# Placing edge values in a counting sort: five of eight chunks scattered to DRAM by indirect DMA, three placed by one-hot matmuls

**Trace summary.** One profiled execution on the slowest core, in us unless ns is written; L12 is line 12 of the kernel. 1 busy time (PEld: TensorE's weight loads), 2 busy tenths in 40 slices (PEclk: granted clock), 3 DMA queues, 4 the chain that ended last, 5 costly groups with the idle time before them and its releaser, 6 DMA issues. The chain is left out here.

```text
span 9845.1 us, 143183 instructions
## 1 busy us (share of the span) xinstructions
PE 6139.6 (62%) x34036; PEld 4343.3 (44%) x34036; DVE 6268.3 (64%) x19166; ACT 4402.6 (45%) x12341; POOL 6599.2 (67%) x6616
## 2 busy tenths in 40 slices
PE   3776367668887566666767677777775444343335
PEld 2444244444454455554444444555544333333335
DVE  7999799968888555545656568999985222211113
ACT  6886688733333233333333324444443333233332
POOL 3998389847777477763777706666655777667773
PEclk6898589877777555558777689999997555555557
DMA  0222132244445222232444526666662222311112
GB/s 14 74 74 71 36 74 74 64 113 128 128 129 123 65 55 54 54 48 84 128 128 129 122 88 172 174 172 173 173 161 67 53 53 53 46 30 27 27 27 38
DMA packets 464024, 861.90 MB, mean 88 GB/s; under 512 B 143184, under 2 KB 204036, under 8 KB 463108
## 3 DMA queue, kind: packets, MB, share of 16 engines
q0 software_dynamic: 226304, 550.69, 24.1%
q1 hardware_dynamic: 236932, 302.17, 10.8%
HBM read 800.28 MB, written 52.14 MB: 87 GB/s over the span
## 5 line engine op out<-in xcount | busy, mean ns | idle before, releaser
L1031 POOL DMA_INDIRECT all_Y<-table,all_row x3328 | 3276.3, 984 | 1496.6 <-issue 1040.9
L1463 POOL DMA_INDIRECT all_Y<-table,all_row x1664 | 1571.1, 944 | 547.6 <-issue 506.3
L557 POOL TENSOR_SCALAR all_acc<-all_Y,all_acc 128x128 f16<-128x128 f16 x1176 | 1318.6, 1133 | 232.7 <-DVE all_acc L492 156.0
L1239 DVE TENSOR_TENSOR all_Y<-all_Y 128x512 f32<-128x512 f32 (+1 forms) x1560 | 945.8, 606 | 187.3 <-issue 61.7
L1077 PE MATMUL be_ps_u<-all_Y,be_onehot 128*128 128x258 f32 x1664 | 678.9, 570 | 300.3 <-DVE all_acc L1251 300.0
L1479 PE MATMUL g1e_ps_u<-all_Y,g1e_onehot 128*128 128x128 f32 x1664 | 428.6, 439 | 631.1 <-DMA all_Y<-table,all_row 476.6
L1479 PE MATMUL g2e_ps_u<-all_Y,g2e_onehot 128*128 128x64 f32 x1664 | 406.5, 426 | 653.1 <-DMA all_Y<-table,all_row 604.4
L1507 DVE TENSOR_TENSOR all_acc<-all_acc,g1e_ps_u 128x128 f32 x832 | 238.9, 287 | 822.9 <-PE g1e_ps_u L1479 716.4
L1077 PE MATMUL a1e_ps_u<-all_Y,a1e_onehot 128*128 128x264 f32 x1664 | 745.1, 577 | 25.2 <-DVE all_acc L1251 22.9
L1507 DVE TENSOR_TENSOR all_acc<-all_acc,g2e_ps_u 128x64 f32 x832 | 183.6, 221 | 878.1 <-PE g2e_ps_u L1479 771.4
L1479 PEld LDWEIGHTS g2e_ps_u<-all_Y,g2e_onehot 128*128 128x128 f32 x1664 | 370.4, 328 | 689.1 <-issue 360.1
(11 more groups left out here) (520 smaller groups left out, 14766.6 us busy)
## 6 DMA issues: line engine op xcount, KB each, us to landing
all_Y<-table,all_row POOLq DMA_INDIRECT x4992, 2.5
all_Y<-lows SPq DMA_DIRECT2D x196, 256.0 KB
all_Y<-codes SPq DMA_DIRECT2D x196, 256.0 KB
a1e_place_row<-places_dst SPq DMA_DIRECT2D x104, 256.0 KB
a2e_place_row<-places_dst SPq DMA_DIRECT2D x104, 256.0 KB
be_place_row<-places_src SPq DMA_DIRECT2D x104, 256.0 KB
te_place_row<-places_src SPq DMA_DIRECT2D x104, 256.0 KB, 3.7
te_flags<-flags_src SPq DMA_DIRECT2D x832, 6.0 KB
```

Source lines behind the costliest of these rows:

```text
L557: pool.tensor_scalar(row1[b][:, k, :], lane16[:, 0:P], row[b][:, k:k + 1], other_t[:, t * 8 + k:t * 8 + k + 1], ALU.is_equal, ALU.mult).th ...
L1031: pool.indirect_dma_start(out=rows[:, r, k, :], out_offset=None, in_=table, in_offset=bass.IndirectOffsetOnAxis(ap=order.row[:, t * 8 + k: ...
L1239: dve.tensor_tensor(out[:, :, :, 0:C], rows[:, r, ks, value_c0:value_c0 + HC].rearrange("p k (h n) -> p k h n", h=H), bc(out[:, :, :, C:C ...
L1463: pool.indirect_dma_start(out=rows[:, r, k, :], out_offset=None, in_=table, in_offset=bass.IndirectOffsetOnAxis(ap=order.row[:, t * 8 + k: ...
```

**Starting point.**

| what | value |
|---|---|
| median of 3 runs | 9848.4 us (9845.28 to 9850.57) |
| the profiled execution's own time | 9847.32 us |
| its span | 9845.1 us |
| busy over the span: TensorE, VectorE, ScalarE, GpSimd | 62%, 64%, 45%, 67% |
| mean granted TensorE clock | 0.708 of full speed |
| ranking by `src`, first to last placing matmul | 252.8 to 955.9 us |
| granted clock in it | 0.91 |
| GpSimd's row marks, both sorts | 1176 operations, 1318.6 us busy, 246.0 to 1948.9 us |
| placing matmuls, both sorts | 3136, 695.1 us busy |

**Reference program.**

```python
def reference(x, src, dst, ...):
    edge_index = jnp.stack([src, dst])
    x = _layernorm(x + _L0_gnn_ref(x, edge_index, ...), axis=-1)   # attention, two layers, sums by dst
    x = _layernorm(x + _L1_gnn_ref(x, ..., edge_index, 6250), axis=-1)   # attention, sums by src
    x = _layernorm(x + _L2_gnn_ref(x, src, dst, ...), axis=-1)     # softmax attention, sums by src
    x = _layernorm(x + _L3_gnn_ref(x, edge_index, ...), axis=-1)   # two normalized convolutions, sums by dst
    return x
```

**Modification.** In the ranking, VectorE also writes the slots of the first five chunks of each batch as integers. GpSimd makes no marks any more: for each of these five chunks it issues an indirect DMA that writes 128 values of 4 bytes to their slots in a DRAM tensor `spots`, which is filled with zeros at the start of the sort. Chunks 5 to 7 are placed by two marks and a matmul as before, both marks by VectorE. After the last batch the DRAM tensor is read back by columns, and seven matmuls with the identity transpose it and add it to the two PSUM banks. The second sort does the same with the same tensor, filled with zeros again.

```diff
--- before.py
+++ after.py
@@ -179,8 +179,8 @@
         lane_i = in_acc.take(NSLOT, dt=I32)
         code_f = [x.rearrange("p b e -> p (b e)").bitcast(F16).rearrange("p (b e) -> p b e", e=P) for x in code]
         ps = [[m.ps(f"ps{q}{h}", [P, 512]) for h in range(2)] for q in range(4)]
-        s_empty, s_loaded, s_low, s_code, s_wide, s_step, s_turned, s_copied, s_stored, s_made = (m.sem(x) for x in (
-            "empty", "loaded", "low", "code", "wide", "step", "turned", "copied", "stored", "made"))
+        s_empty, s_loaded, s_low, s_code, s_wide, s_step, s_turned, s_copied, s_stored, s_made, s_blank = (m.sem(x) for x in (
+            "empty", "loaded", "low", "code", "wide", "step", "turned", "copied", "stored", "made", "blank"))
         with nc.Block() as block:
             @block.sync
             def _(sp):
@@ -192,16 +192,19 @@
                     sp.dma_start(r[E // P - whole:E // P - whole + 1, whole // P, 0:E % P], d[E // P * P:E].rearrange("(p e) -> p e", p=1)).then_inc(s_loaded, 16)
                 if early is not None:
                     early(sp)
+                sp.wait_ge(s_blank, 1)
+                sp.dma_start(spots.rearrange("(p n) a -> p (n a)", p=P), place).then_inc(s_stored, 16)
                 sp.wait_ge(s_low, 1)
                 sp.dma_start(lows.rearrange("(b p) e -> p b e", p=P), low).then_inc(s_stored, 16)
                 sp.wait_ge(s_code, 2)
                 sp.dma_start(codes.rearrange("(b p) e -> p b e", p=P), code_f[0]).then_inc(s_stored, 16)
-                sp.wait_ge(s_stored, 32)
+                sp.wait_ge(s_stored, 48)
 
             @block.gpsimd
             def _(pool):
                 pool.memset(raw[0], (WIN + 1) * P - 1).then_inc(s_empty, 1)
                 pool.memset(raw[1], -CODE).then_inc(s_empty, 1)
+                pool.memset(place, 0.0).then_inc(s_blank, 1)
                 link = Link(pool, s_made)
                 link(pool.iota(lane_i, pattern=[[1, NSLOT]], base=0, channel_multiplier=0))
                 link(pool.tensor_copy(lane16, lane_i))
@@ -391,6 +394,8 @@
         m = Memory(nc, stack, f"rank_{name}")
         in_acc = Region(acc)
         in_y.used = free_y
+        SCATTERED = 5
+        PLACED = 8 - SCATTERED
         low_row = [in_y.take(8 * P, dt=F16) for _ in range(2)]
         code_row = [in_y.take(8 * P, dt=F16) for _ in range(2)]
         turned = [in_y.take(8 * P, dt=F16) for _ in range(2)]
@@ -407,8 +412,10 @@
         scaled = in_acc.take(8)
         column = [in_acc.take(8) for _ in range(2)]
         row = [in_acc.take(8) for _ in range(2)]
-        row1 = [in_acc.take(8, P, dt=F16) for _ in range(2)]
-        column1 = [in_acc.take(8, NSLOT, dt=F16) for _ in range(2)]
+        row1 = [in_acc.take(PLACED, P, dt=F16) for _ in range(2)]
+        column1 = [in_acc.take(PLACED, NSLOT, dt=F16) for _ in range(2)]
+        spot = in_acc.take(NB * SCATTERED, dt=I32)
+        found = in_acc.take(SB, P)
         ps_r = [m.ps(f"ps_r{b}", [P, 512]) for b in range(2)]
         ps_g = [m.ps(f"ps_g{b}", [P, 512]) for b in range(2)]
         ps_p = [m.ps(f"ps_p{h}", [P, 512]) for h in range(2)]
@@ -417,9 +424,11 @@
         s_turned, s_earlier, s_same, s_marks, s_prefix, s_ahead, s_total, s_high, s_base, s_start, s_picked, s_started, s_slot, s_scaled, s_column, s_row, s_hot, s_placed = (
             m.sem(x) for x in ("turned", "earlier", "same", "marks", "prefix", "ahead", "total", "high", "base", "start", "picked", "started", "slot",
                                "scaled", "column", "row", "hot", "placed"))
-        s_step, s_passed, s_away, s_low, s_valued, s_passed_pool, s_spaced, s_unlike, s_own = (
-            m.sem(x) for x in ("step", "passed", "away", "low", "valued", "passed_pool", "spaced", "unlike", "own"))
-        BY_POOL = 6
+        s_step, s_passed, s_away, s_low, s_spaced, s_unlike, s_spot, s_scattered, s_found = (
+            m.sem(x) for x in ("step", "passed", "away", "low", "spaced", "unlike", "spot", "scattered", "found"))
+        full = NSLOT // P
+
+        assert NC - PLACED <= E // P
 
         def batches(eng, step):
             for t in range(NB):
@@ -445,6 +454,10 @@
                         sp.dma_start(to, frm[bass.ds(t * 8, 8), :].rearrange("k e -> (k e)").rearrange("(a n) -> a n", a=1).to_broadcast([P, 8 * P])).then_inc(s_rows[b], 16)
 
                 batches(sp, fetch)
+                sp.wait_ge(s_scattered, 16 * SCATTERED * NB)
+                by_chunk = spots.rearrange("(c p) a -> c (p a)", p=P)
+                sp.dma_start(found[:, 0:full, :], by_chunk[0:full * P, :].rearrange("(b c) p -> c b p", c=P)).then_inc(s_found, 16)
+                sp.dma_start(found[0:NSLOT - full * P, full, :], by_chunk[full * P:NSLOT, :]).then_inc(s_found, 16)
 
             @block.vector
             def _(dve):
@@ -479,6 +492,7 @@
                     if now:
                         dve.wait_ge(s_slot, t + 1)
                         dve.tensor_scalar(scaled, slot, 1.0 / P, -0.5 + 0.5 / P, ALU.mult, ALU.add).then_inc(s_scaled, 1)
+                        dve.tensor_copy(spot[:, t * SCATTERED:(t + 1) * SCATTERED], slot[:, 0:SCATTERED]).then_inc(s_spot, 1)
                     if then:
                         dve.wait_ge(s_unlike, u * 8 + 8)
                         wait(dve, s_earlier, u - 1)
@@ -488,21 +502,20 @@
                         dve.wait_ge(s_scaled, t + 1)
                         dve.tensor_scalar(column[b], scaled, MAGIC, -MAGIC, ALU.add, ALU.add).then_inc(s_column, 1)
                         dve.wait_ge(s_column, t + 1)
-                        wait(dve, s_valued, t * BY_POOL - BY_POOL)
                         dve.scalar_tensor_tensor(row[b], column[b], -float(P), slot, ALU.mult, ALU.add).then_inc(s_row, 1)
-                        for k in range(8):
-                            wait(dve, s_placed, t * 8 + (k - 15))
-                            dve.tensor_scalar(column1[b][:, k, :], lane16, column[b][:, k:k + 1], None, ALU.is_equal).then_inc(s_hot, 1)
-                            if k == 0:
+                        for j in range(PLACED):
+                            k = SCATTERED + j
+                            wait(dve, s_placed, (t - 2) * PLACED + j + 1)
+                            dve.tensor_scalar(column1[b][:, j, :], lane16, column[b][:, k:k + 1], None, ALU.is_equal)
+                            if j == 0:
                                 dve.wait_ge(s_row, t + 1)
-                            if k >= BY_POOL:
-                                dve.tensor_scalar(row1[b][:, k, :], lane16[:, 0:P], row[b][:, k:k + 1], other_t[:, t * 8 + k:t * 8 + k + 1],
-                                                  ALU.is_equal, ALU.mult).then_inc(s_own, 1)
+                            dve.tensor_scalar(row1[b][:, j, :], lane16[:, 0:P], row[b][:, k:k + 1], other_t[:, t * 8 + k:t * 8 + k + 1],
+                                              ALU.is_equal, ALU.mult).then_inc(s_hot, 1)
 
                 dve.tensor_scalar(spaced_t, code_t, 1024.0, None, ALU.mult).then_inc(s_spaced, 1)
                 step(-1, 1)
                 batches(dve, step)
-                dve.wait_ge(s_placed, NC)
+                dve.wait_ge(s_placed, NB * PLACED + 1)
                 link = Link(dve, s_step)
                 for (a0, a1), ps in zip(cuts(), ps_p):
                     link(dve.tensor_copy(value16[:, a0:a1], ps[:, 0:a1 - a0]))
@@ -549,15 +562,13 @@
 
             @block.gpsimd
             def _(pool):
-                def step(t, b):
-                    apart(pool, s_row, t + 1, s_passed_pool)
-                    for k in range(BY_POOL):
-                        if t * 8 + (k - 15) > 0:
-                            apart(pool, s_placed, t * 8 + (k - 15), s_passed_pool)
-                        pool.tensor_scalar(row1[b][:, k, :], lane16[:, 0:P], row[b][:, k:k + 1], other_t[:, t * 8 + k:t * 8 + k + 1],
-                                           ALU.is_equal, ALU.mult).then_inc(s_valued, 1)
-
-                batches(pool, step)
+                for t in range(NB):
+                    pool.wait_ge(s_spot, t + 1)
+                    for k in range(SCATTERED):
+                        pool.indirect_dma_start(
+                            out=spots, out_offset=bass.IndirectOffsetOnAxis(ap=spot[:, t * SCATTERED + k:t * SCATTERED + k + 1], axis=0),
+                            in_=other_t[:, t * 8 + k:t * 8 + k + 1], in_offset=None,
+                        ).then_inc(s_scattered, 16)
 
             @block.tensor
             def _(pe):
@@ -591,27 +602,23 @@
                         last = pe.matmul(ps_e[n][:, k:k + 1], same[n][:, k, :], ones16[:, 0:1], start=True, stop=True)
                     last.then_inc(s_earlier, 1)
 
-                def put(t, b, k):
-                    pe.wait_ge(s_hot, t * 8 + (k + 1))
-                    if k < BY_POOL:
-                        pe.wait_ge(s_valued, t * BY_POOL + (k + 1))
-                    else:
-                        pe.wait_ge(s_own, t * (8 - BY_POOL) + (k - BY_POOL + 1))
```

(32 more changed lines are left out.)

**Outcome.** Slower: a run takes 1.4% more time than it did.

With the change the kernel takes 9982.8 us (median of 6 runs, 9973.42 to 10010.23), beside 9847.8 us before (median of 6 as well): ratio 1.0143, 95% interval 1.0128 to 1.0159. The forecast was 9785 us.

The account below looks back on a forecast made before the run. GpSimd's indirect DMAs were to bound the ranking at 6.75 us a batch, 41 us less a sort, minus 8 us at the end; two sorts gain 66 us, giving 9785 us, range 9690 to 9930.

Parts of the forecast that it names:

- 1.5 us a batch from VectorE: Ranking, VectorE: five of eight wide column marks go, a row mark and small copy come; 5.7 us a batch left.
- ScalarE's 6.1 us: Ranking loop: ScalarE idles 1.04 us a batch before its copy, so it can't go below about 6.1 us.
- GpSimd's pace: Ranking: GpSimd loses six marks, gains five indirect DMAs a batch, 6.75 us with stretch, 0.42 us less than now.
- 1.35 us a scatter: GpSimd in the ranking: 1.25 us per indirect DMA plus an estimated 0.1 us of stretch each.
- 8 us behind the last one: End of each ranking: last landing, reading back and seven transposes, about 8 us.
- Two sorts gain 2 x (41 - 8) = 66 us: Both rankings: each gains 41 us on GpSimd's batches and pays 8 us at the end; 66 us in total.
- a gather's row: Profile row of an indirect DMA in an edge stage, repeating every 1.25 us, taken as each scatter's price.
- The scatters have no partner to wait for: Ranking: scatters wait for no partner, so GpSimd's backlog alone sets the end, with about 8 us behind it.
- The other side of the forecast, 9960 us: Ranking: marks stretch scatters to 1.6 us in the loop, ending it 47 us late; chance of slower 0.30.
- a stretch of about 0.1 us: GpSimd in the ranking: VectorE's seven 16-bit operations a batch stretch each indirect DMA by an estimated 0.1 us.
- a 4-byte write might hold the queue: Scatters' DMA queue: no profile row prices a scattered 4-byte write, which could also hold the queue; no size given.

**Why the prediction was wrong.**

The main cause of the measured outcome: in the second sort, whose edges come in the order of its key, the 128 four-byte writes of one scatter fall next to each other in DRAM, and there they collide. The fetches of the next rows, on the same DMA engines, then take 339 ns a packet on average instead of 116, 2040 of their packets over 1 us where none did, and arrive late; ScalarE and VectorE stand still for 241 and 117 us. That ranking grew by 159 us. With only the layout of the DRAM tensor changed, neighbouring slots 3328 bytes apart, and the read-back to match, it fell from 864 to 683 us, and the kernel went from 1.4% slower than before to 0.4% faster (ratio 0.9964, 0.9950 to 0.9978). With the second sort put back to marks alone, the kernel took 9812.2 us beside 9830.5 us (0.9979, 0.9970 to 0.9989): the first sort's part of the change is a gain.

- VectorE and ScalarE. The forecast took 1.5 us a batch from VectorE and put the floor of the loop at ScalarE's 6.1 us. Right: the first sort's loop ran at 6.02 us a batch, with ScalarE almost never idle.
- GpSimd's pace. The forecast made its backlog the end of the ranking, at 1.35 us a scatter, with 8 us behind the last one. The mechanism was right: GpSimd went on for some 83 us after the loop. The scatters took (925.0 - 245.6) / 490 = 1.39 us each, 18 us more in all, and the rest 9 us, 1 us more; they began 7 us before the first placing matmul. So the first sort won 22 us where 33 were forecast.
- The step that failed is "Two sorts gain 2 x (41 - 8) = 66 us": it gave the second sort the same 33 us as the first. It read the cost of a scatter from a gather's row and took it to be the same for any addresses. The diff is the same for both sorts; the addresses aren't. The first won 22 us, the second lost 159. (The forecast's sum gives 9848.4 - 66 = 9782 us, not 9785; nothing hangs on it.)
- "The scatters have no partner to wait for." True of semaphores: no engine waited for a scatter inside the loop. But they share the DMA engines with the row fetches, and those have partners.
- The other side of the forecast, 9960 us, came near the measured time by luck, with a wrong mechanism. It had VectorE's marks stretch each scatter on GpSimd to 1.6 us. In the second loop a scatter took GpSimd 1.04 us, in the first 1.08 us, and 0.96 us where VectorE was silent: a stretch of about 0.1 us, as estimated. The Trainium skill, "SBUF — State Buffer", section "SBUF: two separate sides", says that VectorE in a two-port mode keeps GpSimd from writing descriptors. The 0.1 us agrees in direction, and it isn't where the time went. The forecast's remark that a 4-byte write might hold the queue pointed to the right place, but without a time.

Three observations bear the cause out. Scatters to fixed addresses 4 bytes apart brought the loss into the first sort (753 us instead of 590 for the loop). Fixed addresses 32, 64 and 512 bytes apart, and slots 3328 bytes apart, all gave loops of 587 to 589 us. And by themselves, with no fetch running, scatters to the slots of the second sort landed after 6.6 us, those of the first after 2.1 us. The first of the former, with nothing else in flight, already took 6.9 us, so the delay begins within one scatter.

The Trainium skill, "DMA: Bandwidth & Descriptors", section "Specifications", says that a transfer under 512 bytes is done as a read-modify-write. That writes into one place then wait for each other would fit the collision; no run here shows that it is the reason. Sharing 512 bytes is not enough by itself: 64 bytes apart, eight writes share them, and no fetch packet took over 1 us; 32 bytes apart 58 packets did, 4 bytes apart 1695. Not settled: whether the writes collide in the DMA engines or at the memory; whether the distance of neighbours counts or the stretch that a whole scatter covers, as the runs changed both together (512 bytes at 4 bytes apart, 4 KB at 32 bytes apart); and why the real slots of the second sort (837 us) are worse than fixed ones 4 bytes apart (753 us).

**What to carry to other kernels.**

Price a scatter by where its elements fall, not by their count: sorted input makes neighbours, and 128 writes of 4 bytes side by side made the row fetches on the same DMA engines take three times as long a packet on average, while the same writes 32 bytes apart cost the loop nothing. A layout that sends neighbours apart (row-major instead of column-major here) was free, and also saved the transposes on the way back. Where one function runs twice on different data, forecast the two runs one by one, and look at what order the data come in.

**What the runs showed of the hardware.**

- A slow write shows up in another queue: the scatters' queue had 1.3% of the engines' time in the second loop, the fetch queue 68.1%, with the same 49 MB of fetches that take 33.2% of a shorter loop otherwise.
- With the scatters at fixed addresses, a spacing of 4 bytes cost 278 ns a fetch packet, 32 bytes 37.6% x 16 x 588 / 26972 = 131 ns, 64 bytes 119 ns, 512 bytes 32.4% x 16 x 585 / 26873 = 113 ns: all but the first leave the loop at its pace.
- A mean per packet hides the delay's shape: with the real slots of the second sort 2040 of some 26900 fetch packets took over 1 us, up to 10.7 us; with the same writes 3328 bytes apart none took more than 0.64 us.
- With ten of the sixteen wide placing matmuls of a batch gone, TensorE's granted clock in the loop fell from 0.91 of full speed to 0.72 in the first sort and 0.61 in the second, means between its two levels of 1.2 and 2.4 GHz, with the engine busy for 402 of 590 us and 442 of 836 us instead of 499 of 703. In the first sort it cost nothing that shows, since ScalarE sets the pace there.
